# Self-waits become turn boundaries, and a window-attention mask moves from TensorE to VectorE

## The diff under test

`yield` is put ahead of nearly every wait of VectorE and ScalarE for a result of their own, so that other parts' pieces can stand between an instruction and the wait for it. The turns of the steps "ac", "ace", "last" and "ce" are new; part "a" now has turns on GpSimd too. In A the bf16 mask matmul is dropped; VectorE adds the mask while it reads the scores from PSUM, takes the maximum from SBUF, and GpSimd subtracts it in place. Cut to its core (the same edit of `step` is made in the stages B to F):

```diff
     "ace": {
         "vector":
-            "e2 a2 c2 a2 e1 a1 e1 c1 a1 c4 a1 e1 c1 e1 c4 a1 c1 e1 c2 e1 a1 c1 e1 c1 a2 e1 c1 a1 e2 c1 e1 "
...
+            "c2 e5 c3 e2 c2 e1 c2 e1 c2 e1 c2 e1 c2 a2 c2 a1 c2 a1 c2 a1 c9 e2 c1 e2 a1 e2 a2 c1 e2 c1 a1 "
...
-        "pool": "c23 h2",
+        "pool": "c4 a2 c2 a1 c1 a1 c2 a1 c1 a1 c2 a1 c11 h2",
...
         def norm_vector_1(v, tag, u, y, x):
-            step(v, "vector", v.tensor_tensor(res[u][:, :, :], y, x[:, :, :], ALU.add), f"{tag}.res")
-            moments(v, tag, u, res[u], 1e-5)
+            mark(v, "vector", v.tensor_tensor(res[u][:, :, :], y, x[:, :, :], ALU.add), f"{tag}.res")
+            yield
+            v.wait_ge(*at(f"{tag}.res"))
+            yield from moments(v, tag, u, res[u], 1e-5)
...
         def a_scores(pe, u):
...
             for g in range(2):
-                to = pa[0:qn, g, :].rearrange("p (r k) -> p r k", r=4)[:, :, 0:kn]
-                pe.matmul(to, z.qg[:, 2 * (u % 2) + g, qs:qs + qn], z.kT[:, :, ks:ks + kn], start=True, stop=False)
-                m = pe.matmul(to, identb[0:qn, 0:qn], over(a_maskb[0:qn, u // 2, 0:kn].unsqueeze(1), [qn, 4, kn]), start=False, stop=True)
+                m = pe.matmul(pa[0:qn, g, :].rearrange("p (r k) -> p r k", r=4)[:, :, 0:kn], z.qg[:, 2 * (u % 2) + g, qs:qs + qn],
+                              z.kT[:, :, ks:ks + kn], start=True, stop=True)
             m.then_inc(*done("tensor", f"A.s_p{u}"))
...
         def a_maxima(v, u):
...
-            step(v, "vector", v.tensor_reduce(z.mx[u % 2][0:qn, :], sc, AX.X, ALU.max), f"A.mx{u}")
-            mark(v, "vector", v.tensor_tensor(z.s[u % 2][0:qn, :, 0:kn], sc, over(z.mx[u % 2][0:qn, :].unsqueeze(2), [qn, AH // 2, kn]), ALU.subtract), f"A.ssub{u}")
+            mark(v, "vector", v.tensor_tensor(z.s[u % 2][0:qn, :, 0:kn], sc, over(a_mask[t][0:qn, 0:kn].unsqueeze(1), [qn, AH // 2, kn]), ALU.add), f"A.sm{u}")
+            yield
+            v.wait_ge(*at(f"A.sm{u}"))
+            mark(v, "vector", v.tensor_reduce(z.mx[u % 2][0:qn, :], z.s[u % 2][0:qn, :, 0:kn], AX.X, ALU.max), f"A.mx{u}")
...
+        def a_pool(g):
+            z = SA
+            for u in range(A_UNITS):
+                qs, qn, ks, kn = QT[u // 2]
+                yield
+                g.wait_ge(*at(f"A.mx{u}"))
+                mark(g, "pool", g.tensor_tensor(z.s[u % 2][0:qn, :, 0:kn], z.s[u % 2][0:qn, :, 0:kn],
+                                                over(z.mx[u % 2][0:qn, :].unsqueeze(2), [qn, AH // 2, kn]), ALU.subtract), f"A.ssub{u}")
```

More of the change, by code:

```diff
@@ L281, in norm_scalar @@
             a.wait_ge(*at(f"{tag}.var"))
-            step(a, "scalar", a.activation(st[:, 6:8], st[:, 4:6], ACT.Ln), f"{tag}.ln")
-            step(a, "scalar", a.activation(st[:, 8:10], st[:, 6:8], ACT.Exp, scale=-0.5), f"{tag}.power")
+            mark(a, "scalar", a.activation(st[:, 6:8], st[:, 4:6], ACT.Ln), f"{tag}.ln")
+            yield
+            a.wait_ge(*at(f"{tag}.ln"))
+            mark(a, "scalar", a.activation(st[:, 8:10], st[:, 6:8], ACT.Exp, scale=-0.5), f"{tag}.power")
+            yield
+            a.wait_ge(*at(f"{tag}.power"))
         def norm_vector_2(v, tag, u, src, dst):
@@ L287, in norm_vector_2 @@
             v.wait_ge(*at(f"{tag}.power"))
-            rsqrt_newton(v, tag, st[:, 8:10], st[:, 4:6], st[:, 10:12])
+            yield from rsqrt_newton(v, tag, st[:, 8:10], st[:, 4:6], st[:, 10:12])
             for i in range(TT):
@@ L376, in a_setup_vector @@
                 step(v, "vector", v.tensor_scalar(a_gates[:, 16 * i:16 * i + 16], head_of[:, :], a_gate[:, i:i + 1], None, ALU.mult), "setup.gates%d" % i)
-            for t in range(len(QT)):
-                step(v, "vector", v.tensor_copy(a_maskb[:, t, :], a_mask[t][:, :]), f"setup.maskb{t}")
-            step(v, "vector", v.tensor_copy(identb[:, :], ident[:, :]), "setup.identb")
         A_UNITS = 2 * len(QT)
@@ L515, in a_heads @@
                                               over(z.g[0:qn, 16:32].unsqueeze(2), [qn, AH, 8]), ALU.mult), f"A.orem{t}")
-            step(v, "vector", v.reciprocal(z.rs[0:qn, 0:16].unsqueeze(2), z.q[0:qn, :, 8:9]), f"A.rs{t}")
-            step(v, "vector", v.tensor_tensor(z.rs[0:qn, 0:16], z.rs[0:qn, 0:16], z.g[0:qn, 0:16], ALU.mult), f"A.grs{t}")
-            step(v, "vector", v.tensor_tensor(z.loc[0:qn, :, :], z.q[0:qn, :, 0:8], over(z.rs[0:qn, 0:16].unsqueeze(2), [qn, AH, 8]), ALU.mult), f"A.loc{t}")
+            mark(v, "vector", v.reciprocal(z.rs[0:qn, 0:16].unsqueeze(2), z.q[0:qn, :, 8:9]), f"A.rs{t}")
+            yield
+            v.wait_ge(*at(f"A.rs{t}"))
+            mark(v, "vector", v.tensor_tensor(z.rs[0:qn, 0:16], z.rs[0:qn, 0:16], z.g[0:qn, 0:16], ALU.mult), f"A.grs{t}")
+            yield
+            v.wait_ge(*at(f"A.grs{t}"))
+            mark(v, "vector", v.tensor_tensor(z.loc[0:qn, :, :], z.q[0:qn, :, 0:8], over(z.rs[0:qn, 0:16].unsqueeze(2), [qn, AH, 8]), ALU.mult), f"A.loc{t}")
+            yield
+            v.wait_ge(*at(f"A.loc{t}"))
             mark(v, "vector", v.tensor_tensor(z.o[0:qn, :, :], z.o[0:qn, :, :], z.loc[0:qn, :, :], ALU.add), f"A.o{t}")
@@ L524, in a_vector @@
             v.wait_ge(*at("A.xT_p"))
-            step(v, "vector", v.tensor_copy(XT[0][:, :], pa[:, 0, 0:S]), "A.xT")
-            step(v, "vector", v.tensor_reduce(z.xp[:, 0, :], XT[0][:, :].rearrange("p (n c) -> p n c", c=POOL), AX.X, ALU.add), "A.xp0")
-            step(v, "vector", v.tensor_scalar(z.xp[:, 0, :], z.xp[:, 0, :], 1.0 / POOL, None, ALU.mult), "A.xp1")
+            mark(v, "vector", v.tensor_copy(XT[0][:, :], pa[:, 0, 0:S]), "A.xT")
+            yield
+            v.wait_ge(*at("A.xT"))
+            mark(v, "vector", v.tensor_reduce(z.xp[:, 0, :], XT[0][:, :].rearrange("p (n c) -> p n c", c=POOL), AX.X, ALU.add), "A.xp0")
+            yield
+            v.wait_ge(*at("A.xp0"))
+            mark(v, "vector", v.tensor_scalar(z.xp[:, 0, :], z.xp[:, 0, :], 1.0 / POOL, None, ALU.mult), "A.xp1")
+            yield
+            v.wait_ge(*at("A.xp1"))
             mark(v, "vector", v.tensor_copy(z.xp[:, 1, :], z.xp[:, 0, :]), "A.xp")
@@ L551, in a_vector @@
             yield
-            a_maxima(v, 0)
+            yield from a_maxima(v, 0)
             yield
@@ L555, in a_vector @@
             for i in range(TT):
-                step(v, "vector", v.tensor_tensor(
+                mark(v, "vector", v.tensor_tensor(
                     z.ls[:, i, :, :].rearrange("p (g r) n -> p g r n", g=2),
@@ L559, in a_vector @@
                     over(a_lmask[:, i:i + 1, :].unsqueeze(1), [P, 2, 4, LN]), ALU.add), f"A.lsm{i}")
-            step(v, "vector", v.tensor_reduce(z.lmx, z.ls, AX.X, ALU.max), "A.lmx")
-            step(v, "vector", v.tensor_tensor(z.ls, z.ls, over(z.lmx.rearrange("p (i h) -> p i h", i=TT).unsqueeze(3), [P, TT, LH, LN]), ALU.subtract), "A.lsub")
+                yield
+                v.wait_ge(*at(f"A.lsm{i}"))
+            mark(v, "vector", v.tensor_reduce(z.lmx, z.ls, AX.X, ALU.max), "A.lmx")
             yield
+            v.wait_ge(*at("A.lmx"))
+            mark(v, "vector", v.tensor_tensor(z.ls, z.ls, over(z.lmx.rearrange("p (i h) -> p i h", i=TT).unsqueeze(3), [P, TT, LH, LN]), ALU.subtract), "A.lsub")
+            yield
+            v.wait_ge(*at("A.lsub"))
             v.wait_ge(*at("A.rem_p"))
@@ L575, in a_vector @@
                     yield
-                    a_maxima(v, u)
+                    yield from a_maxima(v, u)
                 if u == 1:
                     yield
-                    b_statistics(v, first)
+                    yield from b_statistics(v, first)
                 o = u - 1
@@ L586, in a_vector @@
                     yield
-                    a_heads(v, t)
+                    yield from a_heads(v, t)
             yield
@@ L854, in b_statistics @@
-            step(v, "vector", v.tensor_scalar(z.vv[:, 0, :], z.vv[:, 0, :], 1e-5, None, ALU.add), "B.vare")
-            step(v, "vector", v.tensor_scalar(z.vv[:, 1, :], z.vv[:, 1, :], 1e-6, None, ALU.add), "B.vv")
+            mark(v, "vector", v.tensor_tensor(z.mean, me, mo, ALU.add), "B.cmean0")
+            yield
+            v.wait_ge(*at("B.cmean0"))
+            mark(v, "vector", v.tensor_tensor(z.df, me, mo, ALU.subtract), "B.df")
+            yield
+            v.wait_ge(*at("B.df"))
+            mark(v, "vector", v.tensor_scalar(z.mean, z.mean, 0.5, None, ALU.mult), "B.cmean")
@@ new lines, in b_statistics @@
+            yield
+            v.wait_ge(*at("B.cmean"))
+            mark(v, "vector", v.tensor_tensor(z.df, z.df, z.df, ALU.mult), "B.df2")
+            yield
+            v.wait_ge(*at("B.df2"))
+            mark(v, "vector", v.tensor_tensor(z.vv[:, 0, :], ce, co, ALU.add), "B.cv")
+            yield
+            v.wait_ge(*at("B.cv"))
+            mark(v, "vector", v.tensor_scalar(z.vv[:, 0, :], z.vv[:, 0, :], 1.0 / D, None, ALU.mult), "B.cvd")
+            yield
+            v.wait_ge(*at("B.cvd"))
@@ new lines, in b_statistics @@
```

(248 more changed lines are left out.)

122 lines of the change are left out of this document (77 added, 45 removed), and 128 rows, old and new, of the table TURNS.

## The program it belongs to

```python
sc = jnp.einsum('bhnid,bhnjd->bhnij', Qb, Kw) / np.sqrt(D).astype(np.float32)
sc = jnp.where(mask[None, None], sc, -jnp.inf)
p = jax.nn.softmax(sc, axis=-1)
out = jnp.einsum('bhnij,bhnjd->bhnid', p, Vw)
```

## Baseline

| what | value |
|---|---|
| time, median of 3 runs | 5999.01 us (5994.39 to 6000.59) |
| profiled execution: its time, its span | 5998.36 us, 5996.4 us |
| mean granted TensorE clock | 0.927 of full speed |
| TensorE matmuls busy | 5182.8 us, 86% of the span |
| VectorE busy | 4369.9 us, 73% |
| ScalarE busy | 2909.1 us, 49% |
| GpSimd busy | 1467.2 us, 24% |
| chain that ended last, by engine | PE 60%, DVE 21%, issue 6%, DMA 5%, ACT 5%, POOL 2% |
| GpSimd, one 128x1024 f32 tensor_tensor (L1613) | 2372 ns |
| GpSimd, one 128x2048 f32 tensor_tensor (L1346) | 4503 ns |
| PE and VectorE busy from 2500 to 3000 us | 455.22 and 395.85 us of 500 |
| PE and VectorE busy from 150 to 450 us | 203.62 and 152.77 us of 300 |

### One profiled run, no edit

The page is one execution under the profiler, slowest core; times in us unless marked ns, Lnnn a source line. Parts: engine busy times, 40 slices in busy tenths (PEclk is TensorE's granted clock), DMA queues, the critical chain, the costliest instruction groups (busy, mean ns, idle before and its releaser), DMA issues.

```text
span 5996.4 us, 85301 instructions
## 1 busy us (share of the span) xinstructions
PE 5182.8 (86%) x31072; PEld 3934.0 (66%) x31072; DVE 4369.9 (73%) x9792; ACT 2909.1 (49%) x6658; POOL 1467.2 (24%) x417
## 2 busy tenths in 40 slices
PE   4576998979899897989989798998979889898977
PEld 3454776757677575767757576775757667675655
DVE  3367787877778787787878778687777868777653
ACT  1233554545455454545545455554545556454433
POOL 1032231313123131312313131231213223232310
PEclk6778998989899898999989899998989999998999
DMA  1000000000000000000000000000000000000000
GB/s 40 8 5 8 1 6 10 1 15 1 15 1 1 15 1 15 1 15 1 1 15 1 15 1 14 3 1 15 1 15 1 12 5 1 15 1 8 1 8 2
DMA packets 76765, 45.04 MB, mean 8 GB/s; under 512 B 7306, under 2 KB 75892, under 8 KB 76276
## 3 DMA queue, kind: packets, MB, share of 16 engines
q1 hardware_dynamic: 76276, 38.76, 2.4%
HBM read 36.65 MB, written 2.10 MB: 6 GB/s over the span
## 4 chain that ended last, share of the span: by engine, by line
PE 60%; DVE 21%; issue 6%; DMA 5%; ACT 5%; POOL 2%; SPq 1%; DVEq 0%; ACTq 0%
PE ps L1768 11%; PE ps L1758 11%; DMA area<-in_ctx 5%; PE ps L1748 5%; PE ps L771 4%; PE ps L1145 3%; PE ps L780 3%; PE ps L398 3%; PE ps L1491 2%; PE ps L479 2%; DVE area L1816 2%; DVE area L1537 1%; DVE area L505 1%; DVE area L504 1%; PE ps L1137 1%
## 5 line engine op out<-in xcount | busy, mean ns | idle before, releaser
L1346 POOL TENSOR_TENSOR area<-area 128x2048 f32<-128x2048 f32 x128 | 576.3, 4503 | 2279.0 <-DVE area L1197 1250.7
L1758 PE MATMUL ps<-area 128*128 128x128 f32 (+1 forms) x7680 | 1027.7, 279 | 24.8 <-DVE area L1833 23.7
L1768 PE MATMUL ps<-kvT,area 128*128 128x512 f32 (+1 forms) x2048 | 998.5, 569 | 37.4 <-DVE area L1816 35.4
L1816 DVE CUSTOM_DVE_ANT_0 area<-ps,area 128x512 f32<-128x512 f32 (+1 forms) x1024 | 696.2, 680 | 439.9 <-PE ps L1768 433.3
L1758 PEld LDWEIGHTS ps<-area 128*128 128x128 f32 (+1 forms) x7680 | 941.1, 193 | 73.6 <-DVE area L1833 47.5
L1902 ACT ACTIVATE area<-ps 128x512 f32<-128x512 f32 (+1 forms) x1024 | 583.4, 570 | 726.1 <-PE ps L1748 723.2
L1748 PEld LDWEIGHTS ps<-ident,area 128*128 128x128 f32 (+1 forms) x3840 | 462.0, 142 | 393.8 <-issue 181.3
L1748 PE MATMUL ps<-ident,area 128*128 128x128 f32 (+1 forms) x3840 | 601.8, 277 | 43.2 <-ACT area L1894 26.2
L1613 POOL TENSOR_TENSOR area<-area 128x1024 f32<-128x1024 f32 x128 | 300.9, 2372 | 1162.5 <-ACT area L1574 604.9
L1362 POOL TENSOR_TENSOR area<-area 128x2048 f32<-128x2048 f32 x96 | 465.7, 4858 | 313.3 <-DVE area L1279 118.0
L1894 ACT ACTIVATE area<-area 128x1857 f32<-128x1857 f32 x256 | 471.6, 1842 | 78.8 <-DVE area L1821 78.8
(11 more groups left out here) (381 smaller groups left out, 9260.4 us busy)
## 6 DMA issues: line engine op xcount, KB each, us to landing
area<-in_ctx SPq DMA_DIRECT2D x32, 768.0 KB
e_mask<-in_mask_BxS_bf SPq DMA_DIRECT2D x16, 200.1 KB, 3.2
X<-in_x SPq DMA_DIRECT2D x16, 128.0 KB, 2.1
out<-X SPq DMA_DIRECT2D x16, 128.0 KB, 2.0
area<-in_ctx SPq DMA_DIRECT2D x32, 32.5 KB
kvT<-in_L_ffn_Wq SPq DMA_DIRECT2D x1, 512.0 KB
area<-in_L_ffn_Wk SPq DMA_DIRECT2D x1, 512.0 KB
f_we<-in_L_ffn_We SPq DMA_DIRECT2D x1, 512.0 KB
```

The costliest lines, as they stand in the source:

```text
L1346: mark(g, "pool", g.tensor_tensor(z.e.rearrange("p (h d e) -> p h d e", h=4, e=CE), over(z.mix[:, i, 4 * j:4 * j + 4, :].unsqueeze(2), [P, ...
L1758: m = pe.matmul(pf[:, 2, 0:P], SE.pT[g % E_RING][0:erows(t), t % 4, :], SE.kv[0:erows(t), t, :], start=t == 0, stop=t == ET - 1)
L1768: pe.matmul(pf[:, 0, 0:hi - lo], SE.q[:, h, P * i:P * i + P], kvT[0][:, lo:hi], start=True, stop=True)\
L1816: mark(v, "vector", v.tensor_tensor_reduce(out=z.s[n % 2][:, lo:hi], in0=pf[:, 0, 0:hi - lo], in1=z.neg[:, lo:hi], scale=1.0, scalar=z.mx[ ...
```

## Forecast, written ahead of the run

TensorE was taken to set the pace in the steady steps, each closing serially through B and a context load. 73 + 50 - 20 gave about 100 us saved: 5900 us predicted, range 5790 to 6005 us.

## Timing with the edit

New time over old: 0.9785, so faster.

The changed kernel takes 5871.1 us (5862.9 to 5885.0, 4 runs) where the kernel before takes 5999.8 us (4 runs): a ratio of 0.9785, 95% interval 0.9771 to 0.9798, or 129 us less.

What follows compares the result with a forecast made beforehand.

Steps and rivals of the forecast that it cites:

- The matmul term: On TensorE: dropping 192 mask matmuls of 0.380 us saves 73 us, 4.6 us a step; called the surest term.
- VectorE's work in A unchanged: In A: an addition replaces a subtraction, both reading PSUM, 1.13 us either way; the maximum, 1.13 us, now reads SBUF.
- GpSimd's subtraction of about 2.4 us, 230 us in all: In A's chain: GpSimd gains 96 subtractions, some 230 us, on an engine that has room.
- 20 us lost in the filling steps: In steps "a" and "ac", TensorE busy only 204 of 300 us: GpSimd's subtractions in A's chain add 20 us.
- 50 us for the finer pieces and better turns: Other parts' urgent work can stand in self-waits, and the turns are ordered better: an estimated 50 us saved.
- The stretched operations as a sign of self-waits: On VectorE: a 256-column subtraction takes 1192 ns where its equal takes 424, counted towards the gain from finer pieces.
- The way to the other side, GpSimd's hop reaching the end of B: In-order GpSimd: if half of 230 us of hops reaches B's end and the context load, about 6110 us.

## Looking back

### Why the prediction was right, and where its terms were off

The forecast was 5900 us, about 100 us saved; 129 us were measured. The main cause of the saving is that TensorE no longer does the 192 mask matmuls. With the new order and placement, putting them back beside the addition raised the time by 76 us, from 5871.1 to 5947.5 us; leaving them out of the kernel before, with nothing in their place, lowered it by 1.0% (61 us of 6000).

- *The matmul term, 73 us (192 at 0.380 us).* Right in its direction and its size, 61 us in the old order and 75 and 76 us in the new one, but the size is in part luck. The term took each record in full. The records overlap their neighbours, and TensorE's busy time grew by only 46 us (5087.4 to 5133.4 us) when the matmuls were put back. Most of the rest is a second stop at the start of a step, of 2.3 to 3.1 us, that TensorE makes only in the kernels with the matmuls: its idle time there grew from 102.0 us in 12 times to 140.1 us in 24. The prediction had no term for it, and what TensorE waits for is not shown.
- *VectorE's work in A unchanged.* Right: 1129 and 1124 ns after, against 1132 and 1130 ns. VectorE is busy 4246.5 us with the mask on it and 4246.4 us with the mask on TensorE in the same order.
- *GpSimd's subtraction of about 2.4 us, 230 us in all.* Oversized: its median is 1892 ns, and GpSimd's busy time grew by 175 us. It was estimated from an operation on 128 x 1024; A's tiles are 96 x 1024 and 96 x 768.
- *20 us lost in the filling steps.* No sign of it: the first of the loop's once-per-step copies starts at 576.1 us where it started at 584.8 us before.
- *50 us for the finer pieces and better turns.* This is the step that failed: the order was added as a term of its own, and it isn't one. The order with the mask left on TensorE took 5972.7 us against 6001.6 us, 29 us less. With the mask's move made, the order is worth 0.9969 less 0.9785, or 110 us of 6000. The difference is mostly the price of the move itself. Against a kernel that leaves the mask out, the move costs 43 us in the old order, where the hop over GpSimd adds 94 us to ScalarE's wait before its exponentials (91.7 to 185.8 us) and TensorE waits for ScalarE in turn (164 to 217 us). In the new order, where the hop adds 16 us (14.0 to 30.1 us), the move gains 27 us, and why it gains is open.
- *The stretched operations as a sign of self-waits.* Misread. A subtraction of 2.47 us where its equal takes 0.43 us was standing behind GpSimd, as the last section shows, not in a wait for its own engine. The new order took that operation out of GpSimd's way and put others into it (an addition of 0.42 us now takes 3.07 us). VectorE's durations in all went only from 4766 to 4756 us with the order alone. That its busy time fell by 123 us comes from instructions that now overlap, as the finer pieces let them, and with this fall in full the order alone gave only 29 us: VectorE's time was mostly not on the path.
- *The way to the other side, GpSimd's hop reaching the end of B.* Real, but smaller than the 6110 us named. In the old order it ate all but 17 us of what the matmuls gave, as the move alone, 5984.6 us, shows. The prediction treated it as a chance; it is a price that the order decides.
- *Left out.* VectorE's addition frees the PSUM banks of the scores after one operation; the maximum followed by the subtraction freed them after two. TensorE's wait for them falls in the old order (42.9 to 6.4 us) and in the new (36.4 to 7.1 us). What that is worth in time is not shown.
- *Left out.* TensorE's granted clock, the mean of its two levels of 1.2 and 2.4 GHz, rose from 0.927 to 0.938 of full speed. No run holds it fixed, so its share is not shown. Executions of one kernel give it little weight: with the move alone, one at 0.926 took 5984.7 us and one at 0.932 took 5984.6 us.

So the time came within 29 us with the right main cause and, in part, by luck. The matmul term was near its 73 us for a stop that nobody had counted, and the two smaller terms stood in for an interaction: the move and the order alone gave 17 and 29 us, and both made together gave 129.

### What to carry to other kernels

Price a move of work between engines in three parts: the time that the pacing engine is spared, the hop that lengthens a chain, and the moment at which a shared buffer comes free. Here the first came out in either order (61 and 75 us), the buffer came free sooner in either order, and the hop was dear or cheap by the order of the in-order streams. So a placement that is worth 0.3% in the old order (1 to 0.9969) is worth 1.7% here once the turns are made for it (0.9955 to 0.9785). Where two edits are made together, measure each alone before adding up their terms. And before a change of busy time is explained, add up the durations too: overlap changes the one and not the other.
